# First two quarters transposed row by row around a split first product, and one normalise step moved one group later

### What does this kernel compute?

```python
def norm(x):                       # layernorm over the 128 features, then relu
    return maximum((x - mean(x)) / sqrt(var(x) + 1e-5), 0)

h = norm(x); x = x + (A / rowsum(A)) @ h @ W_in + (A.T / colsum(A)) @ h @ W_out
h = norm(x); x = x + (A.T @ h) / colsum(A)[:, None]
h = norm(x); x = x + concat([h, A @ h], axis=1) @ W2
h = norm(x)
h = silu((A @ h) @ W3 + b)
x = x + silu((A @ h) @ W3 + b)
```

### What does the change do?

Slots 0 and 1 of slab 0 lose their place in the loop. Their transposes are issued by adj row tile as each lands (`turn_row`), into two pairs of banks (`psT` for slot 0, `psE` for slots 1 and 3), and between them come the products of row tiles 0 and 1, with the hi-by-hi part (`first_part`) apart from the other two (`other_parts`). Three of the 22 identity matmuls move behind the first row's transposes. On VectorE the low part of row tile 2 goes ahead of the loop, the normalise steps of group 1 go into slots 0 to 2, and those of each later group go one group of slots later, with its split in the group's last slot, not its third. ScalarE's share of that split moves to match, and one adj load is issued ahead of one load of x.

```diff
--- before.py
+++ after.py
@@ -43,7 +43,7 @@
     RING0 = 4
     KEEP = 2
     PAIRS = (T - KEEP) // 2
-    WARM = 22
+    WARM0, WARM1 = 19, 3
 
     adj_t = adj.rearrange("(t p) c -> p t c", p=P)
     x_t = x_in.rearrange("(t p) d -> p t d", p=P)
@@ -236,6 +236,10 @@
 
             return stage[:, q % 4, :, :]
 
+        def turned(J, q):
+
+            return psE if J == 0 and q in (1, 3) else psT
+
         def hn_view(g):
             return acc[:, g * BANK:(g + 1) * BANK]
 
@@ -456,8 +460,8 @@
             for r in range(4):
                 load_first(r)
             sp.dma_start(x[:, BANK:WIDE].rearrange("p (t d) -> p t d", d=P), x_t[:, GT:TS, :]).then_inc(x_loaded[1], 16)
+            load_super(0, 1, guard=False)
             sp.dma_start(x[:, WIDE:2 * WIDE].rearrange("p (t d) -> p t d", d=P), x_t[:, TS:2 * TS, :]).then_inc(x_loaded[2], 16)
-            load_super(0, 1, guard=False)
             slab(0, first=True)
             for J in range(1, SL - 1):
                 slab(J)
@@ -635,7 +639,7 @@
                     g = J * SLOTS + q
                     u = q % 4
                     if q + 2 < SLOTS:
-                        if not (first and q == 0):
+                        if not (first and q < 4):
                             natural_hi(J, q + 2, first)
                     elif not last:
                         natural_hi(J + 1, q + 2 - SLOTS, False)
@@ -648,9 +652,13 @@
                         act.wait_ge(t_lo, g - 3)
                     for b in range(2):
                         act.wait_ge(t_done, 2 * g + b + 1)
-                        act.activation(t_dst(q)[:, b, :], psT[:, b, :], ACT.Copy,
+                        act.activation(t_dst(q)[:, b, :], turned(J, q)[:, b, :], ACT.Copy,
                                        accum_out=cs_part[:, bass.ds(J, 1), (2 * u + b) * SUP + q // 4:(2 * u + b) * SUP + q // 4 + 1]
                                        .rearrange("p a b -> p (a b)")).then_inc(t_out, 1)
+                    if first and q == 3:
+                        split_h(1, pt[:, BANK:2 * BANK], LN0 + 1, ACT.Relu)
+                    if first and 1 <= q < 4:
+                        natural_hi(J, q + 2, first)
                     if hi_on_act(q, last):
 
                         act.wait_ge(t_out, 2 * g + 2)
@@ -661,7 +669,7 @@
                     if last and u == 0 and q // 4 >= 3:
 
                         norm_group(1, q // 4 - 3)
-                    if first and q % 4 == 1 and q // 4 <= NG - 2:
+                    if first and q % 4 == 2 and 1 <= q // 4 <= NG - 2:
                         n = q // 4 + 1
                         split_h(n, pt[:, n % 2 * BANK:(n % 2 + 1) * BANK], LN0 + n, ACT.Relu)
 
@@ -924,8 +932,7 @@
                     dve.wait_ge(hs_hi, 1)
                     dve.scalar_tensor_tensor(h_lo[:, P:BANK], pt[:, P:BANK], 0.0, f32(h_hi[:, P:BANK]),
                                              op0=ALU.max, op1=ALU.subtract).then_inc(hs_lo, 1)
-                    for step in (0, 1):
-                        first_step(1, step)
+                    natural_lo(J, 2)
                 for q in range(SLOTS):
                     g = J * SLOTS + q
                     I, u = q // 4, q % 4
@@ -938,6 +945,8 @@
                     if last and u == 2 and I >= 3:
 
                         split_group(1, I - 3)
+                    if first and q == 2:
+                        split_h(1, pt[:, BANK:2 * BANK], LN0 + 1, True)
                     by_act = hi_on_act(q, last)
                     if not by_act:
                         dve.wait_ge(t_out, 2 * g + 2)
@@ -949,19 +958,15 @@
                         dve.tensor_copy(hi_t, t_dst(q)).then_inc(t_hi, 1)
                     if u == 2 and I >= 1:
                         add_q(J, I - 1, first)
-                    if first and q == 0:
-
-                        natural_lo(J, 2)
-                        first_step(1, 3)
-                    if first and q == 1:
-                        split_h(1, pt[:, BANK:2 * BANK], LN0 + 1, True)
-                    if first and I == 0 and u >= 1:
-                        first_step(2, (0, 1, 3)[u - 1])
-                    elif first and 0 < I and I + 2 < NG:
-                        first_step(I + 2, u)
-                    if first and u == 2 and 1 <= I <= NG - 2:
+                    if first and 1 <= I <= NG - 2:
                         n = I + 1
-                        split_h(n, pt[:, n % 2 * BANK:(n % 2 + 1) * BANK], LN0 + n, True)
+                        if u == 0:
+                            first_step(n, 0)
+                            first_step(n, 1)
+                        if u == 1:
+                            first_step(n, 3)
+                        if u == 3:
+                            split_h(n, pt[:, n % 2 * BANK:(n % 2 + 1) * BANK], LN0 + n, True)
                     if not first:
                         if q == 1:
 
@@ -982,6 +987,11 @@
                     else:
                         dve.wait_ge(t_hi, n_dve)
                     dve.tensor_tensor(lo_t, t_dst(q), f32(hi_t), ALU.subtract).then_inc(t_lo, 1)
+                    if first and q == 0:
+                        first_step(1, 0)
+                        first_step(1, 1)
+                    if first and q == 1:
+                        first_step(1, 3)
                     if last and q == SLOTS - 1:
 
                         chunk_lo(0, 0)
@@ -1311,16 +1321,12 @@
 
                     pe.wait_ge(*nat_landed(J, q))
                     pe.wait_ge(*nat_landed(J, q + 2))
-                    if J == 0 and q == 0:
-                        for h in range(2):
-                            pe.wait_ge(head_in[h], 16)
                 for b in range(2):
-                    if not (isinstance(J, int) and J == 0 and q == 0):
-
-                        pe.wait_ge(t_out, 2 * g + b - 1)
+
+                    pe.wait_ge(t_out, 2 * g + b - (3 if J == 0 and 2 <= q <= 4 else 1))
                     j = 2 * u + b
                     for r in range(4):
-                        end = pe.transpose(psT[:, b, r * P:(r + 1) * P],
+                        end = pe.transpose(turned(J, q)[:, b, r * P:(r + 1) * P],
                                            nat_tile(4 * I + r, j * P, P), ident[:, :])
                     end.then_inc(t_done, 1)
 
@@ -1329,22 +1335,64 @@
                     cs_j = slice((J * TS + j) * P, (J * TS + j + 1) * P)
                     return h_hi[:, cs_j], h_lo[:, cs_j]
 
-                for q in range(SLOTS + LAG):
+                def turn_row(r):
+
+                    if r % 2 == 0:
+                        pe.wait_ge(head_in[r // 2], 16)
+                    else:
+                        pe.wait_ge(*nat_landed(0, r))
+                    for q in range(2):
+                        for b in range(2):
+                            end = pe.transpose(turned(0, q)[:, b, r * P:(r + 1) * P],
+                                               nat_tile(r, (2 * q + b) * P, P), ident[:, :])
+                            if r == 3:
+                                end.then_inc(t_done, 1)
+
+                def first_part(k):
+
+                    for b in range(2):
+                        pe.matmul(psP[:, b, :], h_hi[:, k * P:(k + 1) * P], hi_at(nat_place(0, k))[:, half[b]],
+                                  start=(k == 0), stop=False)
+
+                def other_parts(k, h_lo_ready, count):
+
+                    pe.wait_ge(nat_lo, k + 1)
+                    for b in range(2):
+                        pe.matmul(psP[:, b, :], h_hi[:, k * P:(k + 1) * P], lo_at(nat_place(0, k))[:, half[b]],
+                                  start=False, stop=False)
+                    pe.wait_ge(h_lo_ready, count)
+                    for b in range(2):
+                        end = pe.matmul(psP[:, b, :], h_lo[:, k * P:(k + 1) * P], hi_at(nat_place(0, k))[:, half[b]],
+                                        start=False, stop=False)
+                    end.then_inc(nat_used, 1)
+
+                if first:
+                    turn_row(0)
+                    for n in range(WARM1):
+                        warm()
+                    pe.wait_ge(nat_hi, 1)
+                    pe.wait_ge(tile0_hi, 1)
+                    first_part(0)
+                    turn_row(1)
+                    other_parts(0, tile0_lo, 1)
+                    turn_row(2)
+                    pe.wait_ge(nat_hi, 2)
+                    pe.wait_ge(hs_hi, 1)
+                    first_part(1)
+                    turn_row(3)
+                    other_parts(1, hs_lo, 1)
+                for q in range(2 if first else 0, SLOTS + LAG):
                     g = J * SLOTS + q
                     I, u = q // 4, q % 4
                     if q < SLOTS:
                         if q > 0:
                             transposes(J, q)
-                        if first and q == 0:
-                            pe.wait_ge(tile0_lo, 1)
-                        if first and (q == 1 or I > 0 and u == 0):
```

(11 more changed lines are left out.)

### Where does the old version spend its time?

How to read it: one execution, slowest core, us unless ns; L and a number is a source line. 1 busy time by engine, 2 the same in 40 slices (tenths; PEclk the granted TensorE clock), 3 DMA queues, 4 the chain that set the end, 5 groups by cost and what they waited for, 6 DMA issues and landing times.

```text
span 1233.1 us, 16387 instructions
## 1 busy us (share of the span) xinstructions
PE 1225.4 (99%) x6148; PEld 1026.8 (83%) x6148; DVE 980.2 (79%) x1324; ACT 886.9 (72%) x1467; POOL 86.1 (7%) x76
## 2 busy tenths in 40 slices
PE   9999999999999999999999999999999999999998
PEld 7888888888888888788888788888888888888887
DVE  8998877877787888998999987755548955549888
ACT  7777777777777898888888876655538844458775
POOL 1100000000000222121101101100001000000000
PEclk9999999999999999999999999999999999999999
DMA  8987788778878988999999999766656975768795
GB/s 311 319 304 273 273 293 286 277 290 294 298 282 302 337 308 309 332 363 332 363 347 348 366 342 342 243 253 212 217 203 248 349 256 205 274 238 307 286 391 175
DMA packets 116703, 362.17 MB, mean 294 GB/s; under 512 B 5776, under 2 KB 12688, under 8 KB 116624
## 3 DMA queue, kind: packets, MB, share of 16 engines
q1 hardware_dynamic: 114512, 360.08, 80.7%
q10 hardware_dynamic: 2112, 1.05, 0.3%
HBM read 291.90 MB, written 69.21 MB: 293 GB/s over the span
## 4 chain that ended last, share of the span: by engine, by line
PE 57%; DVE 2%; issue 0%; ACT 0%; DVEq 0%
PE psT L1274 13%; PE psP L1274 13%; PE psQ L1274 7%; PE psT L1276 7%; PE psP L1276 7%; PE psQ L1276 3%; PE psE L1285 1%; DVE lo L1008 1%; PE psP L1250 1%; PE psP L1248 1%; PE psP L1249 1%; PE psE L1529 1%; PE psE L1528 1%; PE psT L1250 1%; PE psT L1249 1%; PE psT L1248 1%
## 5 line engine op out<-in xcount | busy, mean ns | idle before, releaser
L1148 DVE TENSOR_TENSOR lo<-raw,hi 128x1024 fp32r<-128x1024 f32 x231 | 276.2, 1221 | 101.0 <-ACT hi L756 100.4
L756 ACT ACTIVATE hi<-raw 128x1024 fp32r<-128x1024 f32 x231 | 241.2, 1058 | 133.6 <-PE psP L1276 70.9
L984 DVE TENSOR_TENSOR lo<-stage,hi 128x1024 fp32r<-128x1024 f32 x128 | 156.4, 1222 | 56.8 <-ACT hi L659 55.8
L651 ACT ACTIVATE stage<-psT 128x512 f32<-128x512 f32 x256 | 148.7, 587 | 4.6 <-PE psT L1323 4.6
L659 ACT ACTIVATE hi<-stage 128x1024 fp32r<-128x1024 f32 x71 | 75.2, 1059 | 89.8 <-PE psQ L1250 89.5
L1274 PE MATMUL psP<-hi,h_hi 128*128 128x512 f32 x408 | 134.4, 410 | 0.1
L1323 PE MATMUL psT<-ident,raw 128*128 128x128 f32 x1024 | 133.7, 273 | 0.8 <-issue 0.4
L1323 PEld LDWEIGHTS psT<-ident,raw 128*128 128x128 f32 x1024 | 118.5, 140 | 17.8 <-ACT stage L651 2.0
L1008 DVE TENSOR_TENSOR lo<-raw,hi 128x1024 fp32r<-128x1024 f32 x104 | 124.0, 1219 | 7.3 <-ACT hi L724 6.2
L1274 PE MATMUL psP<-lo,h_hi 128*128 128x512 f32 x408 | 126.5, 391 | 0.0
L724 ACT ACTIVATE hi<-raw 128x1024 fp32r<-128x1024 f32 x104 | 108.3, 1057 | 25.2 <-PE psT L1276 12.3
(11 more groups left out here) (228 smaller groups left out, 2244.2 us busy)
## 6 DMA issues: line engine op xcount, KB each, us to landing
raw<-adjT_scratch SPq DMA_DIRECT2D x144, 1024.0 KB, 5.4
raw<-in_adj_dram SPq DMA_DIRECT2D x122, 1024.0 KB, 7.4
adjT_scratch<-stage SPq DMA_DIRECT2D x64, 1024.0 KB, 5.5
keep<-in_adj_dram SPq DMA_DIRECT2D x4, 1024.0 KB, 11.6
keep<-adjT_scratch SPq DMA_DIRECT2D x3, 1024.0 KB, 5.0
raw<-in_adj_dram SPq DMA_DIRECT2D x4, 512.0 KB, 6.5
acc<-adjT_scratch SPq DMA_DIRECT2D x1, 1024.0 KB, 7.0
out_dram<-x ACTq DMA_DIRECT2D x4, 256.0 KB, 7.7
```

What stands on the lines that cost most here:

```text
L651: act.activation(t_dst(q)[:, b, :], psT[:, b, :], ACT.Copy, accum_out=cs_part[:, bass.ds(J, 1), (2 * u + b) * SUP + q // 4:(2 * u + b) * S ...
L756: act.activation(hi_at(place2(n)), tile2(n), ACT.Copy).then_inc(a_hi, 1)
L984: dve.tensor_tensor(lo_t, t_dst(q), f32(hi_t), ALU.subtract).then_inc(t_lo, 1)
L1148: dve.tensor_tensor(lo_at(place2(n)), tile2(n), f32(hi_at(place2(n))), ALU.subtract).then_inc(a_lo, 1)
```

### What were the times without the change?

| | |
|---|---|
| time, median of 3 (range) | 1234.77 us (1234.09 to 1234.96) |
| the profiled execution's own time | 1235.14 us |
| its span in the profile | 1233.1 us |
| TensorE matmul (PE) busy | 1225.4 us, 99% |
| VectorE (DVE) busy | 980.2 us, 79% |
| ScalarE (ACT) busy | 886.9 us, 72% |
| GpSimd (POOL) busy | 86.1 us, 7% |
| granted TensorE clock, share of full | 0.999 |
| HBM traffic over the span | 293 GB/s |

### What was predicted before the run?

TensorE (99% busy) was taken as the bound: 1.1 us gained in the head, some 2 us of waiting for group 2's split, a few tenths later, nothing behind slab 0; 1235.8 us, between 1233.3 and 1237.3.

### Faster or slower?

The kernel needs nearly the same time, 0.25% more.

The changed kernel takes 1238.16 us (median of 12, 1237.58 to 1238.92) against 1234.87 us before (median of 12): 3.3 us more, ratio 1.0025, 95% interval 1.0018 to 1.0033.

The account below looks back on a forecast made before the run.

Parts of the forecast that it names:

- VectorE gives the head's gain back: Slab 0, product needing group 2's split: TensorE waits some 2 us, turning 1.1 us gained into 1.0 to 1.1 behind.
- the head's gain: Slots 0 and 1 of slab 0: gaps around their transposes filled, so slot 2 starts near 13.2 us, about 1.1 sooner.
- near balance, with a few tenths to lose: Slab 0, groups after group 2's split: near balance, losing a few tenths of a us; nothing behind slab 0 changes.
- when group 2's split is done: VectorE, slab 0: first cast near 13.6 us, plus 22.9 and 1.1; split starts near 37.6, ends near 38.3.
- The rival named in the prediction: Slab 0: VectorE's order hides in slack, TensorE never waits for the split, 1.1 us stays: 1233.6 us; no separate chance given.

### Why the direction was right and the size too small

**The main cause.** VectorE ran its operations in program order in every trace here, and the change moved the split of each new group's input from the group's third slot to its last, behind two more low parts of 1.14 us each. TensorE's first product of the next group needs that split. With the split alone put back one slot, and the rest of the change kept, the kernel took 1234.28 us instead of 1238.16, and TensorE's waits for it fell from 3.8 to 0.2 us. With VectorE's and ScalarE's new order alone and TensorE's code as before, it took 1237.43 us against 1234.75.

**Right: VectorE gives the head's gain back.** The prediction set the gain in the head against a later split of group 2 and expected about 2 us of waiting in slot 8. Slot 8 lasted 5.50 us (36.64 to 42.14) where 3.63 is usual (36.53 to 40.16 before): 1.87 us of waiting. That these two agree is luck. The forecast set a product that could begin at 36.2 us, with the head's gain kept, against a split that ends at 38.3. In the trace the product could begin only near 37.4 (0.79 us, the usual time of the transposes, after 36.64), and the split ended at 39.2: both about a microsecond late. Forecast: 1235.8 us; measured: 1238.16, above the upper end of 1237.3 and in an outcome (slower by over 0.2%) that was given 0.09.

**Wrong: "near balance, with a few tenths to lose" in the later groups.** This is the step that failed most. VectorE, working without a pause, took 13.8 us a group before (split to split, 35.69 to 49.47 us), and TensorE 14.6, which looks like room. But the limit is a loop of latency. VectorE's cast in a group's first slot waits until TensorE's product into `psQ` frees a buffer; then come 11.7 us of VectorE work in fixed order with the split at its end (42.41 to 54.13), and on the split waits TensorE's product; 3.2 us later (57.36) the product into `psQ` that follows it has freed the next buffer. The two make the turn of 14.95 us. The turn of the loop shows in VectorE's timeline of the changed kernel:

```profile
42.41 0.69 DVE L958 CAST hi<-stage 128x1024 fp32r<-128x1024 f32 x1 [0.91 <-PE psQ L1260]
...
53.45 0.68 DVE L856 SCALAR_TENSOR_TENSOR h_lo<-pt,h_hi 128x512 fp32r<-128x512 f32 x1
...
57.36 0.69 DVE L958 CAST hi<-stage 128x1024 fp32r<-128x1024 f32 x1 [0.60 <-PE psQ L1260]
```

and in TensorE's (weight loads, the product that waits for this split):

```profile
54.18 0.30 PEld L1284 LDWEIGHTS psP<-hi,h_hi 128*128 128x128 f32 x2 [0.34 <-DVE h_lo L856]
```

From cast to cast it is 14.95 us, against the 14.59 us that a group took before (72.94 for five groups). Each engine waits for the other once a turn: VectorE 0.60 us, TensorE some 0.4. VectorE also waits 0.26 us for ScalarE behind the split (its next operation starts at 54.39), so it had 14.1 us of work in the turn and was not short of time. Five such groups lose 74.66 - 72.94 = 1.72 us, where a few tenths in all were forecast. Moving a 0.60 us copy from ahead of the split to behind it, with the same work, brought the five groups down to 72.60 us and the time to 1236.15 us, so latency and order set the loop, not the amount of work.

The Trainium skill, Perfetto Trace Analysis, section Optimization Strategy, says that one gap repeating on the engine that should be saturated can mean a shortage of buffers for the next tile. The trace agrees in part: VectorE's cast does wait for a buffer, but moving the 0.60 us copy behind the split removed TensorE's repeating gap with the same buffers.

**Mis-sized: when group 2's split is done.** It was put at 37.6 to 38.3 us and ran from 38.54 to 39.2. The first cast came at 13.94 us, not 13.6, and the run from it to the split took 24.60 us, not 24.0 (22.9 + 1.1). The count of operations was right; some of them now directly follow the one whose output they read, and start later (last section). So the product of slot 8 starts 1.96 us later than before, where 1.0 to 1.1 was forecast. 1.96 in slot 8 and 1.72 after it are the 3.7 us between the traces.

**Right in size, but neither steady nor kept: the head's gain.** It was put at 1.1 us, to last until slot 8. The profiled execution shows 0.67 (slot 2 at 13.70 us), yet the same head reached slot 2 at 13.52 us with the normalise in its old order, at 13.37 with the copy moved behind the split, and at 13.25 with the split alone put back, a gain of 1.12. It did not last: in slot 4 TensorE waits 0.20 us for group 1's split and 0.62 us for a low part, and slot 5 begins 0.17 us later than before. Of the gain of 1.12 us, too, only 0.27 was left at slot 5 (25.29 us against 25.56). VectorE takes most of the gain back there already, and the forecast looked for it in slot 8 alone. The gain at slot 2 goes with the pace of the identity matmuls ahead of it, which differs between executions (last section). With the first cast of that last kernel, 13.50 us, slot 8's loss would be 1.96 - 0.44 = 1.5 us, and with the 1.7 after it about 3.2, near the 3.3 between the medians; this sum is an estimate.

**The rival named in the prediction** was that the new order hides in VectorE's slack and the head's gain stays. It did not: TensorE's head alone, with the old order of the normalise, took 1235.08 us against 1234.75 (no difference that can be told), because a wait of 1.3 us for VectorE's low part took the gain back by slot 4. Even the kernel with the split put back ends only 0.5 us below the one before, within its interval.

### What carries over to other kernels?

On an engine that issues in order, the place of a short operation counts more than its length: ask which engine waits for it, and how much work stands in front of it since the last point at which this engine itself was released. Where two engines release each other, compare the run of work from release to release with the partner's, not busy times: 13.8 us of work in 14.6 looked like room, and the loop still took 14.95. A gain at the start of a pipeline is kept only if the engine that feeds it next has slack there: here a head 1.12 us faster was 0.27 us ahead three slots later.

### What did the hardware show that was not expected?

A VectorE operation that reads the output of the one just before it starts about 0.1 us later than one that reads something else. In each such pair the program also makes the second operation wait for the first one's semaphore; which of the two costs the time is not shown. In VectorE's timeline of the changed kernel a cast is followed by the low part that needs it, and statistics by their aggregate:

```profile
14.67 1.23 DVE L989 TENSOR_TENSOR lo<-stage,hi 128x1024 fp32r<-128x1024 f32 x1
15.81 0.86 DVE L828 BATCH_NORM_STATS2 stats<-x 128x6 f32<-128x128 f32 x4
16.71 0.38 DVE L833 BATCH_NORM_AGGREGATE meanvar<-stats 128x2 f32<-128x6 f32 x4
```

```profile
27.50 0.69 DVE L958 CAST hi<-stage 128x1024 fp32r<-128x1024 f32 x1
28.10 0.87 DVE L828 BATCH_NORM_STATS2 stats<-x 128x6 f32<-128x128 f32 x4
```

The first cast, at 13.94 us, is followed by its own low part 0.73 us later; the cast at 27.50 is followed by unrelated statistics after 0.60. Statistics to aggregate take 0.90 us (15.81 to 16.71); in the kernel with the head alone, where an unrelated low part follows the same statistics, it is 0.78 (18.45 to 19.23). Four such pairs in the run to the split (the casts at 13.94 and 22.24 us, the statistics at 15.81 and 28.10), at 0.1 us or a little more each, make up most of the 0.56 us by which it was undersized. The kernel before has unrelated operations in these places.

The identity matmuls run at one of two paces, and the moment of the step differs between executions. Windows of the kernel before, those matmuls alone (stretch, its length, matmul busy and count, weight-load busy and count, granted clock, DMA share, GB/s):

```profile
2.50:3.50 1.00, 1.00 (x7) 1.00 (x6) 1.00 1.19 297
5.50:6.50 1.00, 1.00 (x11) 1.00 (x10) 1.00 0.94 324
6.50:7.00 0.50, 0.50 (x7) 0.50 (x6) 1.00 1.13 385
```

The same of the changed kernel:

```profile
2.50:3.50 1.00, 1.00 (x7) 1.00 (x6) 1.00 1.08 321
5.50:6.50 1.00, 1.00 (x7) 1.00 (x6) 1.00 1.02 401
6.50:7.00 0.50, 0.50 (x4) 0.50 (x3) 1.00 1.00 410
```

At first 7 matmuls are seen in a microsecond, later 7 in half of one, after nothing but identity matmuls since 1.51 us. In the profiled execution of the changed kernel the step comes a good microsecond later than before. From 5.5 to 7.0 us it shows 11 of them, and slot 2 starts at 13.70 us; the three kernels with the same head show 13, 15 and 16, and start it at 13.52, 13.37 and 13.25. These are four executions, and the link is read from them alone. With the old head no such link shows: with 12 (the new order of VectorE and ScalarE alone) slot 2 started at 14.30, with 18 (before) at 14.37. The granted clock reads 1.00 on both sides of the step, the 2.4 GHz level, so these rows do not name the clock as its cause. The Trainium skill, TensorE: Matmul & The Clock Gate, Part 1, says that the array starts at 1.2 GHz and is let up to 2.4 once it is busy. The doubled pace would agree; the granted clock in the rows does not show it, and the cause of the step stays open.
